# A graph aggregation and mixture kernel: who issues transfers, when ScalarE converts, and the order at the start

**Profile.** How to read it: one execution, slowest core, us unless ns; L and a number is a source line. 1 busy time by engine, 2 the same in 40 slices (tenths; PEclk the granted TensorE clock), 3 DMA queues, 4 the chain that set the end, 5 groups by cost and what they waited for, 6 DMA issues and landing times.

```text
span 366.7 us, 7571 instructions
## 1 busy us (share of the span) xinstructions
PE 342.5 (93%) x2618; PEld 260.7 (71%) x2618; DVE 296.9 (81%) x571; ACT 120.3 (33%) x231; POOL 54.7 (15%) x102
## 2 busy tenths in 40 slices
PE   1799999799897999999999999999999999999995
PEld 1688885565443445466767888888888888888884
DVE  7599998768956687897797888888888888888764
ACT  6798653542424212477631303003030030200000
POOL 5000000000000000063823223050130500500000
PEclk9999999969989999999999999999999999999999
DMA  7964122223322250003000012030030300000133
GB/s 163 244 176 150 42 64 57 54 55 81 78 61 59 73 149 17 0 1 122 2 1 0 2 24 93 2 117 0 5 113 1 116 1 2 2 1 2 47 113 123
DMA packets 23813, 22.08 MB, mean 60 GB/s; under 512 B 15978, under 2 KB 16775, under 8 KB 23776
## 3 DMA queue, kind: packets, MB, share of 16 engines
q1 hardware_dynamic: 18212, 18.72, 18.2%
q10 hardware_dynamic: 5564, 2.87, 3.2%
HBM read 12.77 MB, written 2.56 MB: 42 GB/s over the span
## 4 chain that ended last, share of the span: by engine, by line
PE 80%; DVE 5%; ACT 4%; issue 4%; ACTq 2%; DMA 1%; SPq 1%; DVEq 0%
PE ps_g L1336 10%; PE ps_g L1337 10%; PE ps_g L1338 10%; PE ps_g L1155 9%; PE ps_w L1203 6%; PE ps_g L1140 4%; PE ps_a L1336 2%; PE ps_a L1338 2%; PE ps_a L1337 2%; PE ps_w L1336 2%; PE ps_w L1337 2%; PE ps_w L1338 2%; ACTq L386 2%; PE ps_g L1260 2%; DVE x_sb L940 2%
## 5 line engine op out<-in xcount | busy, mean ns | idle before, releaser
L1030 DVE SCALAR_TENSOR_TENSOR x_sb<-ps_g,weight_s,x_sb 125x256 f32<-125x256 f32 (+1 forms) x142 | 75.2, 547 | 19.5 <-PE ps_g L1338 18.4
L834 DVE TENSOR_TENSOR split<-places,keys 125x756 f16<-125x756 int16 (+4 forms) x119 | 74.5, 678 | 19.4 <-PE ps_w L1203 17.4
L1336 PE MATMUL ps_g<-wb_hi,places 128*128 128x256 f16 x212 | 57.8, 273 | 0.1
L1338 PE MATMUL ps_g<-wb_hi,r_sb 128*128 128x256 f16 x212 | 57.8, 273 | 0.0
L1337 PE MATMUL ps_g<-wb_lo,places 128*128 128x256 f16 x212 | 57.8, 273 | 0.0
L1155 PE MATMUL ps_g<-late,r_sb 125*128 125x512 f32 (+3 forms) x120 | 54.1, 563 | 0.8 <-DMA late<-counts 0.8
L1203 PEld LDWEIGHTS ps_w<-split 125*128 125x128 f16 x476 | 30.2, 99 | 16.1 <-issue 8.6
L1203 PE MATMUL ps_w<-split 125*128 125x125 f16 x476 | 36.3, 221 | 4.5 <-DVE split L834 2.7
L1336 PE MATMUL ps_g<-wb_hi,split 128*128 128x256 f16 x142 | 38.7, 273 | 0.0
L1337 PE MATMUL ps_g<-wb_lo,split 128*128 128x256 f16 x142 | 38.7, 273 | 0.0
L1338 PE MATMUL ps_g<-wb_hi,split 128*128 128x256 f16 x142 | 38.7, 273 | 0.0
(11 more groups left out here) (229 smaller groups left out, 675.9 us busy)
## 6 DMA issues: line engine op xcount, KB each, us to landing
stage<-in_L_ffn_W_exp_dram SPq DMA_DIRECT2D x8, 1024.0 KB, 5.2
late<-counts SPq DMA_DIRECT2D x60, 58.6 KB
x_sb<-in_x_dram SPq DMA_DIRECT2D x5, 448.0 KB, 12.2
out_dram<-x_sb SPq DMA_DIRECT2D x10, 224.0 KB
late<-counts ACTq DMA_DIRECT2D x35, 58.6 KB
w_sb<-in_L_gnn_W_dram SPq DMA_DIRECT2D x2, 512.0 KB, 11.0
out_dram<-x_sb ACTq DMA_DIRECT2D x10, 26.0 KB
b_sb<-in_L_gnn_b_dram SPq DMA_DIRECT2D x1, 250.0 KB
```

The costliest lines, as they stand in the source:

```text
L834: nc.vector.tensor_tensor(hot[hot_at(stage, p)][:, 0:n, :].rearrange("p c (k x j) -> p c k x j", k=SEGS, j=2), places_of(windows[s], n), k ...
L1030: nc.vector.scalar_tensor_tensor(out=x_sb[:, i, a:z], in0=bank[0:R, at:at + z - a], scalar=weight_s[:, expert_of(u), i:i + 1], in1=x_sb[:, ...
L1336: nc.tensor.matmul(out_cols, hi_x, wb_hi[par][:, q, k, :], start=(opens and k == 0), stop=False, skip_group_check=True)
L1338: mm = nc.tensor.matmul(out_cols, lo_x, wb_hi[par][:, q, k, :], start=False, stop=(k == 1), skip_group_check=True)
```

**Old kernel.**

| | before |
|---|---|
| median of the runs | 368.37 us |
| the profiled execution | 368.55 us, its span 366.7 us |
| TensorE (PE) busy | 342.5 us (93%) |
| VectorE (DVE) busy | 296.9 us (81%) |
| ScalarE (ACT) busy | 120.3 us (33%) |
| GpSimd (POOL) busy | 54.7 us (15%) |
| mean granted clock of TensorE | 0.985 |
| the chain that ended last, by engine | PE 80%, DVE 5%, ACT 4%, issue 4% |

**Computes.**

```python
def gnn(x, edge_index, W1, b1, W2, b2):
    h = relu(x @ W1 + b1) @ W2 + b2
    row, col = edge_index
    return h + segment_sum(h[col], row, num_segments=h.shape[0])

def ffn(x, W_gate, b_gate, W_thr, b_thr, W_exp, b_exp):      # 8 experts
    gate = softmax(x @ W_gate + b_gate)
    adapted = gate - sigmoid(x @ W_thr + b_thr) * 0.25
    w = adapted * (adapted >= 0)
    w = w / where(sum(w) == 0, 1, sum(w))
    ex_out = einsum('td,edf->etf', x, W_exp) + b_exp[:, None, :]
    return einsum('etf,te->tf', ex_out, w)

# x: 1250 x 512 f32; 40000 edges (src, dst), sorted by dst
x = x + gnn(layernorm(x), stack([src, dst]), ...)            # row = src, col = dst
x = x + ffn(layernorm(x), ...)
```

**Modification.**

1. ScalarE issued the second strip of a group's transfers in every group from 14 on. Now it does so only in odd groups from 15 on; SyncE issues the rest. ScalarE's table pieces and its conversions of weights stand in even groups, and the conversion of the four sums T1 to T4 of expert 1 is two of half the size.
2. The pieces of the first two tiles stood in groups 13, 14 (three each) and 15, 16, 17 (two each), and none in 18 to 20. Now tile 0 has groups 13 to 15 with two pieces each, and tile 1 has groups 16 to 20.
3. At the start TensorE turns the ends of the chunks into a row ahead of the second turn of keys and of x, ScalarE takes the first tile's moments between the two placements of keys, and VectorE sets its registers earlier.

```diff
-        ACT_MOVES = 14
+        ACT_MOVES = 15
...
                 move(sp, g, 0, begun)
-                if g < ACT_MOVES:
+                if g < ACT_MOVES or g % 2 == 0:
                     move(sp, g, 1, begun)
...
             act.wait_ge(keys_turned, 1)
             (placement of the first keys)
+            moments(0)
             act.wait_ge(keys_turned, 2)
             (placement of the second keys)
             turned(0)
             turned(1)
-            for i in range(MOMENTS_AHEAD):
+            for i in range(1, MOMENTS_AHEAD):
                 moments(i)
...
-                if n == 2:
+                if n == 2 and e > 1:
                     act.wait_ge(t_added, 4 * e)
                     (all of hi[:, T1:T4 + 1] from t_sum)
+                if n >= 2 and e == 1:
+                    a = T1 + 2 * (n - 2)
+                    act.wait_ge(t_added, 4)
+                    nc.scalar.activation(hi[:, a:a + 2, :, :], t_sum[:, a - T1:a - T1 + 2, :, :], ACT.Copy,
+                                         scale=WSCALE).then_inc(wb_hi_done, 1)
...
+            pieces_done = 1 + PIECES_AHEAD + MOMENTS_AHEAD
             for g in range(first_out, NG):
                 block_out(g)
-                if g >= ACT_MOVES:
+                if g >= ACT_MOVES and g % 2 == 1:
                     act.wait_ge(win_out, g + 1)
                     move(act, g, 1, begun)
-                if 1 + PIECES_AHEAD + MOMENTS_AHEAD + g - first_out < PIECES:
-                    table(1 + PIECES_AHEAD + MOMENTS_AHEAD + g - first_out)
-                if g in (38, 40, 42):
+                if g >= ACT_MOVES - 1 and g % 2 == 0 and pieces_done < PIECES:
+                    table(pieces_done)
+                    pieces_done += 1
+                if g in (38, 40, 42, 44):
                     high_blocks(1, (g - 38) // 2)
-                if g == 33:
+                if g == 34:
                     (we_hi, 2048 columns)
-                if g == 35:
+                if g == 36:
                     (wg_2, 36 columns)
...
+            turn_keys(0, lo_f, ps_w[0])
+            pe.wait_ge(ends_ready, 1)
+            for a in range(2):
+                row = nc.tensor.matmul(ps_a[0:1, a * NV:(a + 1) * NV], wmax[:, a:a + 1], ident[0:NV, 0:NV], start=True, stop=True)
+            row.then_inc(wrows_ready, 1)
+            turn_keys(1, pos_f, ps_w[1])
...
+            pe.sem_inc(hot_used, 1)
             turn_x(0)
-            pe.wait_ge(ends_ready, 1)
-            (the same two products, and wrows_ready)
-            pe.sem_inc(hot_used, 1)
             turn_x(1)
...
                     if i == 0:
-                        g = SLOTTED + n // 3
+                        g = SLOTTED + n // 2
                     if i == 1:
-                        g = SLOTTED + 2 + n // 2
+                        g = max(g, SLOTTED + 3)
```

More of the change, by code:

```diff
@@ L763, in _ @@
                                     AX_X, ALU.max).then_inc(ends_ready, 1)
+            word_reg = dve.alloc_register("dve_word")
+            turn_reg = dve.alloc_register("dve_turn")
+            end_reg = [dve.alloc_register(f"dve_end{s}") for s in range(4)]
+            need_reg = dve.alloc_register("dve_need")
+            dve.reg_mov(turn_reg, 0)
+            for s in range(4):
+                dve.reg_mov(end_reg[s], 0)
             dve.wait_ge(wrows_ready, 1)
@@ L784, in _ @@
             nc.vector.tensor_tensor(wtab[:, 0:NG], row_span[:, :], row_from[:, :], ALU.add).then_inc(wtab_ready, 1)
[L786 to L792, removed]
             dve.wait_ge(wtab_ready, 2)
@@ L918, in low_block @@
                 of = {B11: w[:, 0:2, 0:H], B21: w[:, 2:4, 0:H], B22: w[:, 2:4, H:D]}
-                dve.wait_ge(wb_hi_done, 3 * (e - 1) + (1 if q == B11 else 2 if q <= B22 else 3))
+                dve.wait_ge(wb_hi_done, 3 * (e - 1) + (1 if q == B11 else 2 if q <= B22 else 3) + (1 if e > 1 or q >= T1 + 2 else 0))
                 nc.vector.scalar_tensor_tensor(out=wb_lo[e % 2][:, q, :, :], in0=of[q] if q <= B22 else t_sum[:, q - T1, :, :],
@@ L1099, in _, with turn_keys @@
             turned.then_inc(hits_turned, 1)
-            for a, (key, bank) in enumerate(((lo_f, ps_w[0]), (pos_f, ps_w[1]))):
+            def turn_keys(a, key, bank):
                 pe.wait_ge(keys_ready, a + 1)
@@ L1116, in turn_x @@
                 t.then_inc(x_turned, 1)
+            pe.sem_inc(hot_used, 1)
             turn_x(0)
-            pe.wait_ge(ends_ready, 1)
-            for a in range(2):
-                row = nc.tensor.matmul(ps_a[0:1, a * NV:(a + 1) * NV], wmax[:, a:a + 1], ident[0:NV, 0:NV], start=True, stop=True)
-            row.then_inc(wrows_ready, 1)
-            pe.sem_inc(hot_used, 1)
             turn_x(1)
```

**After the run.** Change in run time: -3.2%.

The changed kernel took 355.44 us (median of 4 runs, 354.76 to 356.85) beside 367.31 us before (4 runs, 366.07 to 368.53): a ratio of 0.968, with a 95% interval of 0.963 to 0.974, or 11.9 us less. The profiled execution took 356.85 us, its span is 355.0 us.

What follows compares the result with a forecast made beforehand. TensorE was taken to set the pace in the aggregation stage, standing still only for ScalarE's emptying of count banks. Gap, waits and start summed to 13 us, less about 3 for VectorE and SyncE: 358.6 us, from 355.8 to 363.2.

Steps and rivals of the forecast that it cites:

- the 3 us taken off: Deduction from the 13 us sum, for VectorE's comparisons and column sums and SyncE's added issues: about 3 us.
- the filled gap: Groups 18 to 20: filling takes back about 2.1 us of TensorE idle time and 2.5 us of slow clock.
- a few listed places: Aggregation stage, 56 to 136 us: TensorE stands still only where ScalarE hasn't emptied the bank of counts two groups back.
- Issues and conversions kept in separate groups: Aggregation after the gap: waits from a conversion and an issue in successive groups should go, about 6.5 us.
- two big waits: TensorE waits of 1.31 and 2.02 us, where a conversion and an issue stood in successive groups, should go.
- a slow stretch behind one of them: Behind the 1.31 us wait: products that took 3.43 us instead of 1.84.
- two small waits: Small TensorE waits at 108 and 125 us, expected to go and counted within the about 6.5 us.
- Turning the chunk ends and taking the first moments earlier at the start: Kernel start: row chain and moments both come about 1.4 us earlier, passed on as TensorE is full from 20 to 56 us.
- The prediction's sum: All gains together, before the deduction: 13 us.
- VectorE was to become a second limit: Aggregation: VectorE's comparisons and column sums take 7 to 8 us per tile, about what TensorE then needs.
- SyncE was to fall behind: SyncE, three 0.78 us issues per two groups, lags; count buffers block ScalarE, TensorE's slow clock returns: 371 us.

**Why the prediction was right in direction and too cautious in size.**

The forecast was 358.6 us, from 355.8 to 363.2; the kernel took 355.44 us, 11.9 us less than before (367.31 us) and just under the range. The step that put the forecast too high is the 3 us taken off for VectorE and SyncE as second limits, which did not show. The step that was furthest off is the price of the filled gap, 4.6 us against 0.8.

**The main cause of the gain is that SyncE took over 18 of the 35 transfers that ScalarE used to issue in the aggregation stage.** Put back alone, with all else changed, these issues made the kernel take 362.6 us: 7.2 of the 11.9 us. ScalarE must copy each group's counts out of PSUM before TensorE may count two groups later. Each issue puts its next copy off by 0.9 us (1.28 us from copy to copy with an issue between, 0.38 for the copy). Where a piece of the table of places or a conversion of weights stood in the same round, ScalarE's work was longer than TensorE's. From group 37 to 42 the kernel with these issues put back needed 8.5 us, the changed one 7.3. From group 47 to 53, where ScalarE has only copies and issues, it lost 0.4 us at most against the changed one.

**What bounds the stage: right engine named, wrong picture.** The prediction said that TensorE sets the pace and stands still at a few listed places, and it added those up. The matmul rows of the waits hold only 5.5 us for ScalarE's copies. The weight loads' row, 12.0 us before and 5.6 after, told more: ScalarE held TensorE a little in many groups. With the issues put back the loss grew by 0.9 to 1.5 us in every five groups from 32 to 47.

**Issues and conversions kept in separate groups: predicted 6.5 us, measured 8.8.** With both put back as they were the kernel took 364.2 us. The prediction expected two big waits, a slow stretch behind one of them and two small waits to go once no conversion shares its group with an issue. These come to 5.6 us in the profile and not 6.5 (1.31, 2.02, 1.6, 0.19 and 0.47). The picture was right in kind: moving two conversions, one of them of 2048 columns, back by one group, where they met an issue, brought a wait of 1.47 us and 357.1 us. But it holds for every table piece and conversion and not only at the big waits, so the term was a quarter too small. What makes it work is that half of the issues left ScalarE. Without that, even with the conversions in their new groups, 7.2 of the 8.8 us are lost; their old places cost the other 1.6.

**Filling the gap in groups 18 to 20: predicted 4.6 us, measured 0.8.** This is the term that failed most. The prediction gave it 2.1 us of idle time and 2.5 us of slow clock. With the pieces of the first two tiles put back the kernel took 356.25 us, and group 21 began 0.28 us later. The idle time in those groups was a wait for ScalarE's round of 2.0 us. Handing over issues shortens that round by itself, and giving TensorE more to do does not: in the kernel that had the pieces in the gap and an issue in every group, the filling brought group 21 forward by only 0.5 us, and waits of 0.99 and 0.34 us stood in groups 19 and 20. By the medians that kernel (364.2 us) is 3.1 us faster than the one before, and the new start has 0.8 to 2.3 us of that, so even there the filling was worth at most half of the 4.6. So the idle time was counted under the wrong part. The slow clock was read from one profiled execution. In one set of runs of the kernel before, executions with a mean granted clock of 0.994 took 366.2 to 366.3 us and those with 0.979 took 369.4 to 369.8. The slow stretches vary from execution to execution. Part of the gain is clock all the same: the changed kernel's execution at 0.993 took 356.85 us, 9.4 us less than those of the kernel before at 0.993 to 0.994, but two others of its executions reached 0.997 and 1.000 and took 354.8 us, and of the kernel before none of 22 was above 0.994. No run isolates that part.

**Turning the chunk ends and taking the first moments earlier at the start: predicted 1.4 us, measured 0.8 to 2.3.** With it undone the first piece of tile 0 begins 1.4 us later, group 47 1.3 us later and the span ends 0.8 us later. The medians say 2.3 us (357.7 us). The term is right as far as the runs can tell.

**The 3 us taken off: the step that put the whole range above the measured time.** The prediction's sum was 13 us (its terms make 12.5), and the changed kernel is 13.0 us ahead at the bias products behind the aggregation. That the sum comes so near is luck, as one term was 3.8 us too large, another 2.3 too small, and about 4 us of the 13.0 are slow clock of the one profiled execution of the kernel before. VectorE was to become a second limit. Its idle time in wait of TensorE fell from 16.9 to 2.3 us, so it came close, yet TensorE's weight loads waited for its one-hots 2.3 us in all, less than the 3.7 us before. SyncE was to fall behind. It still spends 16.4 us from 57 to 121 us waiting for copies. TensorE waited 0.35 us more for one tile's transfers and 0.25 us more before the last tile, and the trace shows no more that the two engines took. What was in fact given back in the profiled execution, 1.7 us, came from a cause not named: TensorE's granted clock of 0.58 from 128 to 132 us, which made eight products take 4.42 us instead of 2.73. With four products of zeros put into the 0.85 us wait ahead of the last tile the clock stayed at 0.997 or more in five executions of five (355.15 us); another kernel waited 0.88 us at the same place and kept its clock, so what decides it stays open.

The parts undone one by one cost 8.8, 0.8 and 2.3 us by their medians, 11.9 in all. That they add up so exactly is partly luck, as each median is uncertain by about 1 us.

The Trainium skill, DMA: Bandwidth & Descriptors, section "Issuing engines are not separate DMA queues", says that transfers started by different engines run on the same DMA engines and that using several saves only the time the sequencer needs to start them. The trace agrees: the kernel moved 22.08 MB in all, and the counts in 95 transfers, before and after, and what left ScalarE was the starting time of about 0.8 us each, for 18 of them.

**What to carry to other kernels.**

An engine that is a third busy can set the pace: add up, for one period of the loop, all it must do in order, and count issues of transfers (0.9 us each here, not in its busy time), then hand them to an engine that waits anyway, first in the rounds that hold other work too. When two parts of a change remove the same wait, price it once, with the part that removes it alone: more work for the engine that waits does not shorten the round that it waits for. Take slow-clock time out of a sum that rests on one profiled execution, and read the waits of the weight loads beside those of the matmuls.

**What the runs showed of the hardware that wasn't expected.**

- The granted clock of TensorE differs between executions of one kernel, and the time with it: of the kernel before, in one set of runs, 366.2 to 366.3 us at 0.994 and 369.4 to 369.8 us at 0.979. In another set two executions at 0.994 took 367.5 and 367.6 us, so the mean clock doesn't tell all. The same wait of 1.47 us ahead of group 36 was followed by two pieces in 3.42 us (0.83 over that stretch of 10 us) in one kernel's profile and in 1.84 us in another's. The Trainium skill, TensorE: Matmul & The Clock Gate, section "What's actually happening", says that how many products run slow at the start of a kernel varies between runs of the same kernel. In these runs the number varies in mid-kernel as well.
- An issue costs ScalarE more than its 0.78 us: with every group's issue put back, the next copy started 1.28 us after the one before it when an issue stood between, and a copy alone takes 0.38 us. So an issue takes 0.9 us of ScalarE.
